# Small loads on a second DMA queue, a raw ring of six, shared memory and a new order in a graph layer with a mixture of experts

### What is the reference?

```
ln(v) = (v - mean(v)) / sqrt(var(v) + 1e-5)                    # over the 128 features
h  = item_feat @ W_item.T + b_item                             # 10000 x 128
x1 = x + relu(adj @ h + ln(x) @ W_user.T + b_user)             # adj 10000 x 10000, float32
z  = ln(x1)
logits  = z @ Wg + bg + bias                                   # 8 experts
combine = softmax of the top 2 logits, scattered to 8 experts
hid = relu(einsum('td,edh->teh', z, W1) + b1)                  # 8 experts of width 256
y   = einsum('teh,ehd->ted', hid, W2) + b2
out = x1 + einsum('ted,te->td', y, combine)
```

### What does the change do?

SyncE's DMA queue keeps items, adjacency, the first x and the stores; the constants, the selector, the bias b2, the later x, the xT and the eight weight pieces are issued by ScalarE, after its first four high splits or at their slots, each behind the same semaphore waits as before (the tables put them in other slots). The raw ring has six places in place of five; the ring of high parts stays at five and that of low parts at four. `rows` and `xln_hi` take the same memory, and so do `cols` and `xln_lo`. The low splits of chunks 20 and 59 go to GpSimd. One more adjacency chunk is requested before the loop. The tables of slots are new, and with them which expert pieces VectorE splits.

```diff
--- before.py
+++ after.py
@@ -40,10 +40,10 @@
           for b, w in enumerate(WIDTHS) for t in range(0, TILES, SLOT_COLS // w)]
 CH = len(CHUNKS)
 LAST_CHUNK = [max(c for c in range(CH) if CHUNKS[c][0] == b) for b in range(BLOCKS)]
-RING, LO_RING = 5, 4
+RING, HI_RING, LO_RING = 6, 5, 4
 AHEAD_HI, AHEAD_LO = 4, 3
 
-ADJ_LOW_BY_POOL = ()
+ADJ_LOW_BY_POOL = (20, 59)
 EPS = 1e-5
 
 
@@ -71,61 +71,61 @@
 H_AHEAD = 5
 H_BEFORE_HI = ((0, 1), (2,), (3,), (4,))
 H_BEFORE_LO = ((0, 1, 2), (3,), (4,))
-ADJ_BEHIND_ITEMS = {3: (0, 1), 4: (2,), 5: (3,), 6: (4,)}
+ADJ_BEHIND_ITEMS = {3: (0, 1), 4: (2,), 5: (3,), 6: (4, 5)}
 assert H_BEFORE_HI[-1][-1] == H_BEFORE_LO[-1][-1] == H_AHEAD - 1
-H_MADE = [-18, -14, -10, -6, -2, 2, 8, 13, 13, 17, 20, 22, 27, 30, 36, 42, 42, 43, 51, 58]
-H_LOW = [-17, -13, -9, -5, -1, 2, 11, 13, 15, 19, 23, 23, 29, 30, 37, 45, 45, 45, 52, 61]
+H_MADE = [-18, -14, -10, -6, -2, 2, 7, 10, 12, 15, 19, 25, 26, 30, 31, 43, 43, 43, 50, 63]
+H_LOW = [-17, -13, -9, -5, -1, 2, 11, 13, 16, 17, 21, 26, 29, 32, 32, 44, 44, 47, 52, 66]
 
 ONE, TWO, TAIL_SLOT = TILES, 2 * TILES, 3 * TILES
-SMALLS, SMALLS_LOW = 8, 26
-LOAD_X = [None, 72, ONE + 52]
-LOAD_XT = [57, ONE + 61, TWO + 34]
-X_BIAS = [58, ONE + 69, TWO + 72]
-X_STATS = [None, ONE + 35, ONE + 55]
-X_ROOT = [None, ONE + 32, ONE + 62]
-X_SHIFT = [3, ONE + 37, ONE + 62]
-X_NORM = [20, ONE + 38, ONE + 72]
-TURN_X = [38, ONE + 45, TWO + 3]
-XLN_LO = [52, ONE + 48, TWO + 4]
-USER = [70, ONE + 66, TWO + 12]
-X1 = [ONE + 1, TWO + 6, TAIL_SLOT + 1]
-TURN_X1 = [ONE + 1, TWO + 10, TAIL_SLOT + 4]
-X1_SHIFT = [ONE + 3, TWO + 15, TAIL_SLOT + 8]
-X1_NORM = [ONE + 8, TWO + 17, TAIL_SLOT + 10]
-TURN_LN = [ONE + 13, TWO + 22, TAIL_SLOT + 12]
-LN_LO = [ONE + 13, TWO + 24, TAIL_SLOT + 16]
-GATE = [ONE + 15, TWO + 29, TAIL_SLOT + 15]
-ROUTE_TOP = [ONE + 15, TWO + 29, TAIL_SLOT + 22]
-ROUTE_EXP = [ONE + 19, TWO + 34, TAIL_SLOT + 26]
-TURN_C = [ONE + 28, TWO + 41, TAIL_SLOT + 29]
-SPREAD = [ONE + 31, TWO + 43, TAIL_SLOT + 35]
-RESULT = [TWO + 41, TAIL_SLOT + 39, TAIL_SLOT + 174]
-STORE = [TWO + 47, TAIL_SLOT + 48, TAIL_SLOT + 186]
-W_LOAD = [11, 20, 58] + [ONE + i for i in (5, 13, 18, 34, 45)]
-W_SPLIT = [20, 46, 76] + [ONE + i for i in (8, 14, 28, 36, 49)]
-W_LOW = [13, 43] + [ONE + i for i in (7, 21, 25, 27, 46, 51)]
-
-LAYER1 = [[ONE + i for i in (27, 30, 42, 46, 47, 50, 52, 59, 63, 66, 68, 71)] + [TWO + i for i in (0, 2, 5, 6)],
-          [TWO + i for i in (29, 38, 47, 48, 69, 73, 74, 76)] + [TAIL_SLOT + i for i in (1, 3, 5, 6, 7, 8, 11, 20)],
-          [TAIL_SLOT + i for i in (20, 25, 27, 31, 52, 53, 54, 55, 59, 67, 69, 72, 73, 77, 86, 99)]]
-RELU = [[ONE + i for i in (29, 31, 38, 44, 47, 50, 54, 61, 62, 64, 65, 68, 75)] + [TWO + i for i in (3, 7, 17)],
-        [TWO + i for i in (39, 44, 52, 53, 66, 69, 72, 77)] + [TAIL_SLOT + i for i in (2, 6, 7, 8, 9, 10, 11, 22)],
-        [TAIL_SLOT + i for i in (24, 30, 39, 40, 42, 49, 50, 52, 54, 65, 67, 70, 71, 72, 87, 100)]]
-WEIGH = [[ONE + i for i in (33, 36, 40, 48, 49, 51, 55, 64, 65, 66, 68, 74)] + [TWO + i for i in (2, 15, 16, 20)],
-         [TWO + i for i in (47, 50, 55, 64, 77, 78)] + [TAIL_SLOT + i for i in (0, 1, 3, 6, 7, 8, 9, 10, 14, 27)],
-         [TAIL_SLOT + i for i in (35, 38, 47, 48, 53, 54, 56, 60, 61, 76, 77, 87, 90, 96, 111, 117)]]
-SPLIT_HI = [[ONE + i for i in (35, 39, 41, 50, 53, 56, 60, 69, 70, 73)] + [TWO + i for i in (4, 6, 16, 23, 24, 28)],
-            [TWO + i for i in (49, 55, 59, 70, 78)] + [TAIL_SLOT + i for i in (0, 1, 4, 6, 8, 9, 10, 11, 13, 21, 27)],
-            [TAIL_SLOT + i for i in (36, 40, 42, 51, 58, 59, 64, 69, 71, 82, 83, 93, 94, 102, 114, 119)]]
-SPLIT_LO = [[ONE + i for i in (39, 42, 43, 53, 56, 57, 60, 71, 74)] + [TWO + i for i in (0, 7, 8, 14, 21, 32, 38)],
-            [TWO + i for i in (59, 61, 62, 73, 78)] + [TAIL_SLOT + i for i in (1, 2, 3, 7, 9, 10, 12, 13, 15, 20, 32)],
-            [TAIL_SLOT + i for i in (44, 46, 47, 54, 61, 62, 71, 81, 82, 83, 84, 101, 102, 104, 119, 123)]]
-LAYER2 = [[ONE + i for i in (49, 54, 56, 60, 66, 70, 74)] + [TWO + i for i in (3, 4, 5, 10, 17, 26, 35, 36, 39)],
-          [TWO + i for i in (66, 72, 73)] + [TAIL_SLOT + i for i in (1, 5, 6, 7, 8, 9, 11, 14, 15, 18, 23, 29, 38)],
-          [TAIL_SLOT + i for i in (54, 60, 62, 66, 74, 75, 82, 90, 95, 114, 126, 131, 132, 146, 162, 173)]]
-HIGH_BY_VECTOR = [(0, 1, 3, 4, 7, 8), (1, 2, 3, 5, 15), (0, 5, 6, 8, 10, 12)]
-LOW_BY_VECTOR = [(2, 6, 7), (1, 2, 11, 15), (3, 5, 6, 7, 10, 12, 14, 15)]
-SLOTS = TAIL_SLOT + 187
+SMALLS, SMALLS_LOW = 3, 66
+LOAD_X = [None, 77, ONE + 44]
+LOAD_XT = [58, ONE + 59, TWO + 34]
+X_BIAS = [66, ONE + 67, TWO + 72]
+X_STATS = [None, ONE + 24, ONE + 48]
+X_ROOT = [None, ONE + 20, ONE + 55]
+X_SHIFT = [24, ONE + 28, ONE + 62]
+X_NORM = [29, ONE + 32, ONE + 65]
+TURN_X = [43, ONE + 41, ONE + 69]
+XLN_LO = [51, ONE + 46, ONE + 73]
+USER = [70, ONE + 61, TWO + 2]
+X1 = [ONE + 2, TWO + 4, TAIL_SLOT + 2]
+TURN_X1 = [ONE + 8, TWO + 8, TAIL_SLOT + 7]
+X1_SHIFT = [ONE + 13, TWO + 13, TAIL_SLOT + 9]
+X1_NORM = [ONE + 15, TWO + 14, TAIL_SLOT + 17]
+TURN_LN = [ONE + 17, TWO + 22, TAIL_SLOT + 14]
+LN_LO = [ONE + 18, TWO + 25, TAIL_SLOT + 21]
+GATE = [ONE + 17, TWO + 30, TAIL_SLOT + 21]
+ROUTE_TOP = [ONE + 17, TWO + 30, TAIL_SLOT + 23]
+ROUTE_EXP = [ONE + 17, TWO + 35, TAIL_SLOT + 26]
+TURN_C = [ONE + 22, TWO + 41, TAIL_SLOT + 32]
+SPREAD = [ONE + 23, TWO + 46, TAIL_SLOT + 36]
+RESULT = [TWO + 55, TAIL_SLOT + 56, TAIL_SLOT + 170]
+STORE = [TWO + 59, TAIL_SLOT + 57, TAIL_SLOT + 190]
+W_LOAD = [5, 18, 66] + [ONE + i for i in (7, 9, 18, 26, 44)]
+W_SPLIT = [19, 47] + [ONE + i for i in (6, 11, 13, 34, 37, 46)]
+W_LOW = [21, 49, 76] + [ONE + i for i in (12, 17, 25, 34, 41)]
+
+LAYER1 = [[ONE + i for i in (22, 25, 30, 31, 32, 36, 41, 51, 52, 58, 66, 69, 74, 77)] + [TWO + i for i in (6, 10)],
+          [TWO + i for i in (33, 38, 49, 52, 65, 66, 70, 72)] + [TAIL_SLOT + i for i in (1, 4, 6, 8, 9, 10, 14, 24)],
+          [TAIL_SLOT + i for i in (25, 26, 29, 35, 44, 46, 48, 58, 65, 83, 92, 101, 104, 105, 112, 118)]]
+RELU = [[ONE + i for i in (25, 26, 31, 33, 36, 37, 45, 50, 52, 58, 69, 70, 72)] + [TWO + i for i in (0, 6, 18)],
+        [TWO + i for i in (39, 40, 47, 50, 65, 68, 70, 73)] + [TAIL_SLOT + i for i in (0, 3, 4, 5, 8, 13, 14, 31)],
+        [TAIL_SLOT + i for i in (31, 38, 39, 40, 48, 56, 58, 66, 70, 84, 96, 97, 99, 100, 110, 113)]]
+WEIGH = [[ONE + i for i in (27, 28, 33, 35, 37, 38, 47, 51, 53, 62, 70, 73)] + [TWO + i for i in (1, 10, 11, 19)],
+         [TWO + i for i in (47, 48, 57, 63, 73, 77, 78)] + [TAIL_SLOT + i for i in (1, 6, 7, 8, 9, 12, 15, 17, 34)],
+         [TAIL_SLOT + i for i in (44, 48, 49, 50, 55, 67, 69, 74, 76, 96, 101, 102, 104, 113, 133, 140)]]
+SPLIT_HI = [[ONE + i for i in (34, 35, 39, 42, 43, 46, 50, 56, 60, 74)] + [TWO + i for i in (3, 4, 12, 18, 19, 24)],
+            [TWO + i for i in (55, 56, 60, 71, 75)] + [TAIL_SLOT + i for i in (0, 1, 2, 4, 7, 8, 11, 14, 17, 25, 36)],
+            [TAIL_SLOT + i for i in (47, 54, 58, 67, 68, 70, 78, 90, 96, 98, 103, 104, 106, 116, 124, 134)]]
+SPLIT_LO = [[ONE + i for i in (33, 34, 38, 44, 48, 49, 53, 58, 65, 76)] + [TWO + i for i in (7, 18, 19, 24, 30, 32)],
+            [TWO + i for i in (58, 59, 61, 63, 69, 74, 76)] + [TAIL_SLOT + i for i in (2, 4, 9, 12, 20, 28, 29, 38, 43)],
+            [TAIL_SLOT + i for i in (51, 53, 54, 70, 88, 94, 103, 106, 109, 111, 116, 117, 119, 122, 127, 137)]]
+LAYER2 = [[ONE + i for i in (45, 46, 47, 52, 54, 55, 57, 68, 78)] + [TWO + i for i in (5, 9, 24, 30, 36, 39, 54)],
+          [TWO + i for i in (69, 70, 72, 76)] + [TAIL_SLOT + i for i in (2, 8, 9, 12, 14, 15, 18, 22, 28, 32, 40, 55)],
+          [TAIL_SLOT + i for i in (65, 66, 67, 92, 106, 109, 114, 119, 121, 122, 123, 124, 126, 153, 159, 169)]]
+HIGH_BY_VECTOR = [(0, 3, 5, 8, 9, 12, 15), (0, 1, 2, 5, 6, 7, 15), (2, 3, 4, 7)]
+LOW_BY_VECTOR = [(1, 2, 3, 7, 8, 9, 13, 15), (1, 2, 9, 10, 14), (3, 5, 7, 10, 11, 12)]
+SLOTS = TAIL_SLOT + 191
 
 C_ID, C_WU, C_WG, C_B1, C_BU, C_IOTA, C_SIGN, C_BG, C_BIAS, C_END = 0, 128, 256, 264, 280, 281, 313, 314, 346, 378
 
@@ -144,7 +144,7 @@
             return ctx.enter_context(nc.semaphore(name))
 
         raw = sb("raw", [P, RING, SLOT_COLS])
-        adj_hi = sb("adj_hi", [P, RING, SLOT_COLS], F32R)
+        adj_hi = sb("adj_hi", [P, HI_RING, SLOT_COLS], F32R)
         adj_lo = sb("adj_lo", [P, LO_RING, SLOT_COLS], F32R)
         h_hi = sb("h_hi", [P, TILES, D], F32R)
         h_lo = sb("h_lo", [P, TILES, D], F32R)
@@ -158,14 +158,16 @@
         b2_both = sb("b2_both", [CR, D], F32R)
 
         x_rows = sb("x_rows", [P, Q, D])
-        rows = sb("rows", [P, Q, D])
-        cols = sb("cols", [P, BANK])
+        with nc.sbuf_tensor("rows", [P, Q, D], F32) as rows:
+            pass
+        xln_hi = sb("xln_hi", [P, BANK], F32R)
+        with nc.sbuf_tensor("cols", [P, BANK], F32) as cols:
+            pass
+        xln_lo = sb("xln_lo", [P, BANK], F32R)
         xT_sb = sb("xT_sb", [P, BANK])
```

(98 more changed lines are left out.)

### What does the profiler show before the change?

The page is one execution under the profiler, slowest core; times in us unless marked ns, Lnnn a source line. Parts: engine busy times, 40 slices in busy tenths (PEclk is TensorE's granted clock), DMA queues, the critical chain, the costliest instruction groups (busy, mean ns, idle before and its releaser), DMA issues.

```text
span 265.8 us, 3797 instructions; the slowest of 8 cores (256.8 to 265.8 us)
## 1 busy us (share of the span) xinstructions
PE 231.3 (87%) x1226; PEld 195.6 (74%) x1226; DVE 213.7 (80%) x386; ACT 170.5 (64%) x244; POOL 63.0 (24%) x52
## 2 busy tenths in 40 slices
PE   2687949997429997899789999999999999999995
PEld 2686849997318775677668888888687788786883
DVE  0678867898469698789789899889787967989994
ACT  1356536567355874875668987896676657756761
...
GB/s 134 281 309 320 226 314 239 259 289 175 282 296 249 291 286 296 280 299 261 312 256 308 269 326 337 307 318 243 294 309 300 317 22 0 1 0 39 2 0 39
DMA packets 20232, 60.37 MB, mean 227 GB/s; under 512 B 2239, under 2 KB 3964, under 8 KB 20214
## 3 DMA queue, kind: packets, MB, share of 16 engines
...
## 4 chain that ended last, share of the span: by engine, by line
PE 39%; DMA 28%; DVE 19%; ACT 7%; issue 5%; SPq 1%; DVEq 0%; ACTq 0%
DMA raw<-adjT_dram 18%; DVE adj_lo L745 11%; PE acc L428 8%; PE acc L429 7%; PE acc L430 7%; DMA x_rows<-x_dram 6%; DMA hid_sb<-itemT_dram 4%; ACT adj_hi L577 3%; PE hid L428 2%; PE hid L430 2%; PE hid L429 2%; PE y L428 2%; PE y L430 2%; PE y L429 2%; ACT h_hi L577 2%
## 5 line engine op out<-in xcount | busy, mean ns | idle before, releaser
L577 ACT ACTIVATE adj_hi<-raw 128x1000 fp32r<-128x1000 f32 (+1 forms) x110 | 108.7, 990 | 52.1 <-DMA raw<-adjT_dram 46.3
L745 DVE TENSOR_TENSOR adj_lo<-raw,adj_hi 128x1000 fp32r<-128x1000 f32 x98 | 118.6, 1224 | 21.0 <-ACT adj_hi L577 18.5
L428 PE MATMUL acc<-adj_hi,h_hi 128*128 128x500 f32 (+1 forms) x234 | 87.5, 374 | 10.0 <-DVE adj_lo L745 9.0
L429 PE MATMUL acc<-adj_lo,h_hi 128*128 128x500 f32 (+1 forms) x234 | 84.0, 359 | 0.0
L430 PE MATMUL acc<-adj_hi,h_lo 128*128 128x500 f32 (+1 forms) x234 | 84.0, 359 | 0.0
L428 PEld LDWEIGHTS acc<-adj_hi,h_hi 128*128 128x128 f32 x234 | 45.5, 195 | 18.1 <-ACT adj_hi L577 6.8
L430 PEld LDWEIGHTS acc<-adj_hi,h_lo 128*128 128x128 f32 x234 | 45.5, 194 | 6.1
L429 PEld LDWEIGHTS acc<-adj_lo,h_hi 128*128 128x128 f32 x234 | 45.7, 195 | 4.2
L691 POOL TENSOR_TENSOR hid_lo<-hid_sb,hid_hi 128x250 fp32r<-128x250 f32 (+1 forms) x25 | 30.5, 1230 | 73.4 <-ACT hid_hi L577 46.3
L611 ACT ACTIVATE pre<-hid,cst 128x250 f32<-128x250 f32 (+1 forms) x32 | 18.0, 565 | 7.5 <-PE hid L430 5.3
L441 PE MATMUL hid<-x1T,hid_sb 128*128 128x128 f32 x80 | 14.0, 330 | 8.9 <-DMA hid_sb<-itemT_dram 8.9
(11 more groups left out here) (121 smaller groups left out, 307.1 us busy)
## 6 DMA issues: line engine op xcount, KB each, us to landing
raw<-adjT_dram SPq DMA_DIRECT2D x97, 500.0 KB, 6.3
...
```

Of the source, the lines that this page charges most:

```text
L428: pe.matmul(out, hi, m_hi, start=start, stop=False)
L429: pe.matmul(out, hi, m_lo, start=False, stop=False)
L577: return act.activation(out, in_, ACT.Copy)
L745: last = dve.tensor_tensor(adj_lo[:, c % LO_RING, 0:n], raw[:, c % RING, 0:n], adj_hi[:, c % RING, 0:n], ALU.subtract)
```

### What were the times without the change?

| what | value |
|---|---|
| median of 3 runs | 266.8 us (266.41 to 268.19) |
| profiled execution, its own time | 267.81 us |
| its span on the slowest core | 265.8 us |
| spans of the 8 cores | 256.8 to 265.8 us |
| TensorE busy | 231.3 us (87%) |
| VectorE busy | 213.7 us (80%) |
| ScalarE busy | 170.5 us (64%) |
| GpSimd busy | 63.0 us (24%) |
| moved by DMA | 60.37 MB, 227 GB/s over the span |

### Did it help?

Change in run time: +3.5%.

| | before | after |
|---|---|---|
| median | 266.7 us (10 runs, 266.06 to 271.1) | 276.95 us (10 runs, 274.26 to 277.38) |
| ratio after to before | | 1.035 (95% interval 1.031 to 1.039) |
| span of the profiled execution | 265.8 us | 275.6 us |
| spans of the 8 cores | 256.8 to 265.8 us | 268.5 to 275.6 us |
| TensorE busy, slowest core | 231.3 us (87%) | 237.1 us (86%) |

A forecast was written before the change was run, and what follows sets the result against it. Until about 213 us adjacency and item streaming, limited by five raw places, was taken as the bound, then TensorE alone. Gains 2.7 + 1 + 1 less 1 make 3.7 us, giving 263.1 us, range 258.5 to 268.5.

The forecast's parts named there:

- the new order: Tail after the stream: one layer 2 product of block 1, three matmuls of about 0.36 us, moves into the stream; 1 us gained.
- small loads on ScalarE's queue: Weights and x leave SyncE's queue, freeing adjacency behind them: 1 us gained; ScalarE's thirteen issues and waits: 1 us lost.
- the ring of six: Stretches 45:75 and 75:105: a sixth raw place lifts DMA busy share to 0.95 from 0.90 and 0.91; 2.7 us gained.
- The way to the other side: DMA already the limit, sixth place only lengthens landings, ScalarE stalls some 6 us on its loads: 271 us; slower chance 0.20.
- GpSimd's low splits of chunks 20 and 59 and of the shared memory: Two low splits given to GpSimd, and buffers sharing memory: counted as nothing.

### Why was the prediction wrong?

Forecast were 263.1 us (258.5 to 268.5); measured were 276.95 us, outside the range and on the other side.

**Main cause.** The new slot tables and the move of the small loads to ScalarE leave too little time between what one engine (or a load) delivers and the engine that reads it. Every engine goes through its slots in order, so one late load or result stopped all engines in turn. The evidence: 26 slot numbers in or just ahead of block 1 were moved so that producers and readers stand further apart (those of the chain that normalises block 0's result and routes it to the experts, of six weight pieces, and of the x of blocks 1 and 2), and queue, ring, memory and the rest of the new order were kept. The kernel went from 1.035 to 0.991 (0.986 to 0.996) of the time of the kernel before. Nine numbers of that chain alone, put into a kernel with the old order and a ring of six, took it from 0.984 (0.975 to 0.993) to 1.002 (0.996 to 1.007).

**How it works.** ScalarE's high splits of adjacency run four chunks ahead of TensorE; in block 1 a chunk holds two tiles, one for each slot. At its slot 15 of block 1 it has behind it the high split of the chunk for slots 22 and 23. The change puts the normalising of block 0 there and TensorE's turn of the result at slot 17: to go on with tile 17, TensorE must wait until ScalarE has split a chunk that it needs three chunks later, and has split two weight pieces, each issued only 4 slots before its split. The run-ahead of three chunks, which should cover late loads, is spent on this. Before, normalising stood at 8 and the turn at 13, so that the split to wait for was only two chunks ahead, and the one weight piece split just before it had landed. TensorE's wait there went from at most 2.1 us to 7.6 to 12.4 us; VectorE's low splits, which free the places of raw adjacency, waited for the late high splits and then, for some 3 us, for the router in the same slot; few raw places came free, and the DMA share fell to 0.61 from 90 to 105 us. TensorE also lost clock: from 75 to 105 us the granted clock was 0.77 on the slowest core where it had been 0.88. After its stop of 7.6 us the adjacency matmuls there started 0.42 us apart for some 4 us, where 0.23 us is their pace before and after: the granted clock was 0.50 there, the 1.2 GHz level in place of 2.4 GHz.

**The step that failed: the new order as a gain of 1 us.** The prediction counted one product of layer 2 that moves from the tail into the stream, and gave the tables no cost. Measured on a ring of six with the small loads on SyncE's queue in both, the new order (with the two low splits on GpSimd) took the kernel from 0.984 to 1.024, so the step was a loss of about 4%, not a gain of 1 us. Counting pieces in the tail said nothing: the tail grew because 39 matmuls were left over from the stream. The tables had to be read as distances between engines: normalising and turn stood at slots 8 and 13 before and at 15 and 17 after; the high split of weight piece 7 came four slots behind its load before (45 and 49) and two after (44 and 46). Not every distance shrank, though. Load and split of piece 4 were at 13 and 14 before and at 9 and 13 after; but the load needs the place of piece 2, whose high split the new tables put at slot 6 of block 1 in place of slot 76 of block 0, so it is issued late on either queue. Load and statistics of the x of block 2 were at 52 and 55 before and at 44 and 48 after; there the queue made the wait, which fell from 5.2 to 7.9 us to at most 2.0 us with the loads back on SyncE.

**The step that was mis-sized: small loads on ScalarE's queue, 1 us gained and 1 us lost.** The prediction saw that ScalarE would wait for its own loads, and priced it at 1 us. What it missed is that a slot number means another time on another engine. SyncE, which only issues transfers, reaches its slots early: in the kernel before (core 1) it issued weight piece 4 at its slot 13 at 86.06 us, and ScalarE came to the split at slot 14 at 93.38 us, 7.3 us later, without a wait. In the changed kernel (core 6) ScalarE issued it at 85.50 us and came to the split, four slots behind, at 91.8 us, 6.3 us later, and stood 1.60 us. It waits 8.7 us for weight pieces on this core, 4.6 us of it just ahead of the rows; VectorE waits 5.2 to 7.9 us for the x of block 2. With the loads put back on SyncE's queue alone, the ratio fell from 1.035 to 1.024, so about 1%, some 3 us, comes with the queue, where the prediction had 1 us against 1 us; with the splits of weight pieces 3 and 4 moved nine slots back (and a root of GpSimd four), to 1.022. A weight piece takes 7.7 to 8.3 us to land (medians of the page after). ScalarE's slots in block 1 take about 1.1 us each (in the kernel with 26 numbers moved it issues at slots 7 and 44 at 79.41 and 118.58 us), so an estimate is that eight slots are needed; pieces 3, 4 and 7 and the x of block 2 were given two to four, and in the kernel with 26 numbers moved pieces 3 to 7, with ten to thirteen, had no wait. The x of block 2 needed still more: it was taken up 10.7 to 13.4 us after its issue on ScalarE's queue, and 7.1 to 9.0 us after it with the same slots on SyncE's. The Trainium skill, "DMA: Bandwidth & Descriptors", section "Issuing engines are not separate DMA queues", says that issuing DMAs from several engines only saves the issuing time on the sequencer. The runs agree in that no gain shows: with ScalarE's queue and wide distances the kernel (0.991) is no faster than with the ring of six alone (0.984), though the two differ in the order as well. They also show a cost, the late x.

**The step that held: the ring of six.** The prediction worked out that five places for raw adjacency limit the stream and estimated 2.7 us from the sixth. Alone it gave 3.6 us (264.42 to 260.8 us, ratio 0.984, 0.975 to 0.993), with a DMA share of 0.94 to 0.97 where 0.90 to 0.92 had stood on the slowest core, and a landing time of 6.7 us in place of 6.3. The changed kernel probably has this gain too, hidden by its stops: up to 75 us it is ahead of the kernel before (420 matmuls against 409), then it stops.

**The way to the other side that the prediction named**, 271 us with ScalarE stalled some 6 us on its own loads and no gain from the sixth place, had one half right: ScalarE, in order, stalls on its own loads in front of high splits. Its other half, that the sixth place only lengthens the landing, the run with the ring of six alone refuted (1.6% faster). It left out that such a stall reaches TensorE through the chain and not through missing chunks.

**What stays open.** The shares of the single distances were not all measured; they overlap, as a stop taken away brings up the next one (undoing the nine numbers alone in the changed kernel gave 1.021, with an interval of 1.004 to 1.039; widening the chain, pieces 3 and 4 and the x gave 1.020; pieces 2, 5, 6 and 7 besides gave 0.991). Whether ScalarE's queue with wide distances costs anything against SyncE's (0.991 against 0.984, overlapping intervals) was not settled. The cost of GpSimd's low splits of chunks 20 and 59 and of the shared memory, which the prediction put at nothing, was not taken apart; the kernel at 0.991 still has both, so they are not the main loss. Why the x of block 2 lands later on ScalarE's queue is open.
